# Batch 0's lattice rows on ScalarE, and a reordered tail, in an attention and gated feed-forward layer

**Profiler page.** The page is one execution under the profiler, slowest core; times in us unless marked ns, Lnnn a source line. Parts: engine busy times, 40 slices in busy tenths (PEclk is TensorE's granted clock), DMA queues, the critical chain, the costliest instruction groups (busy, mean ns, idle before and its releaser), DMA issues.

```text
span 378.1 us, 10922 instructions
## 1 busy us (share of the span) xinstructions
PE 345.5 (91%) x4197; PEld 226.3 (60%) x4197; DVE 318.6 (84%) x536; ACT 300.8 (80%) x335; POOL 242.5 (64%) x437
## 2 busy tenths in 40 slices
PE   7759896999999999999999999999999999989692
PEld 7456453566566666656576657665656675657372
DVE  3886989789899998999989999999989878977544
ACT  1212798698889988999899888997899999999521
POOL 4432757744788668865888398857884637473632
PEclk9998999699999999999999999999999999999998
DMA  4364687876844775467745674467347731100010
GB/s 113 58 221 137 195 243 199 258 220 196 212 129 111 199 194 153 127 176 199 187 128 145 190 203 149 119 186 193 118 118 198 186 105 29 32 29 3 0 29 28
DMA packets 41305, 54.01 MB, mean 143 GB/s; under 512 B 4230, under 2 KB 35974, under 8 KB 39670
## 3 DMA queue, kind: packets, MB, share of 16 engines
q1 hardware_dynamic: 36407, 50.84, 46.9%
q10 hardware_dynamic: 4847, 2.49, 3.0%
HBM read 38.69 MB, written 14.61 MB: 141 GB/s over the span
## 4 chain that ended last, share of the span: by engine, by line
PE 48%; DVE 16%; ACT 14%; issue 11%; POOL 8%; DMA 1%; SPq 1%; POOLq 0%; DVEq 0%; ACTq 0%
PE raw L555 21%; PE side_bank L555 12%; PE sums L555 10%; ACT probs L901 8%; ACT probs L896 6%; DVE probs L1167 5%; PE side_bank L680 4%; DVE parts L1201 2%; POOL probs L1048 2%; POOL x L1090 2%; POOL x L1086 2%; DMA probs<-in_L_attn_hex_w 1%; DVE bn L1255 1%; POOL rstd L1078 1%; DVE res L1267 1%
## 5 line engine op out<-in xcount | busy, mean ns | idle before, releaser
L1167 DVE SCALAR_TENSOR_TENSOR probs<-probs,scal,raw 128x1024 f32<-128x1024 f32 x144 | 182.1, 1273 | 18.0 <-PE raw L555 17.3
L896 ACT ACTIVATE probs<-raw 128x1024 f32<-128x1024 f32 x144 | 147.5, 1024 | 28.2 <-PE raw L555 22.6
L901 ACT ACTIVATE probs<-probs 128x1024 f32<-128x1024 f32 x144 | 151.8, 1057 | 0.0
L1048 POOL TENSOR_SCALAR_AFFINE_SELECT probs<-probs 128x128 f32<-128x128 f32 x256 | 72.1, 306 | 70.3 <-ACT probs L901 68.5
L555 PE MATMUL raw<-q_stack,k_stack 72*64 72x64 bf16 (+4 forms) x1024 | 89.3, 237 | 6.5 <-DVE probs L1167 4.8
L555 PE MATMUL raw<-i_stack,j_stack 111*128 111x64 bf16 (+4 forms) x640 | 88.6, 276 | 1.6 <-ACT probs L896 1.1
L555 PEld LDWEIGHTS raw<-q_stack,k_stack 72*64 72x64 bf16 (+1 forms) x1024 | 50.2, 106 | 47.9 <-issue 20.9
L555 PE MATMUL sums<-probs,values 128*32 128x224 f32 (+3 forms) x1280 | 71.8, 347 | 1.2 <-POOL probs L1048 1.2
L555 PEld LDWEIGHTS raw<-i_stack,j_stack 111*128 111x128 bf16 (+1 forms) x640 | 46.4, 100 | 33.1 <-issue 12.0
L555 PEld LDWEIGHTS sums<-probs,values 128*32 128x32 f32 x1280 | 32.4, 110 | 30.0 <-issue 11.4
L1055 POOL TENSOR_TENSOR whole<-whole,parts 128x512 f32<-128x512 f32 x22 | 26.5, 1203 | 17.9 <-DVE parts L1201 17.9
(11 more groups left out here) (161 smaller groups left out, 397.1 us busy)
## 6 DMA issues: line engine op xcount, KB each, us to landing
q_stack<-q_rows SPq DMA_DIRECT2D x16, 288.0 KB
k_stack<-k_rows SPq DMA_DIRECT2D x16, 288.0 KB
q_stack<-q_rows SPq DMA_DIRECT2D x24, 192.0 KB
k_stack<-k_rows SPq DMA_DIRECT2D x24, 192.0 KB
i_stack<-hamming_i SPq DMA_DIRECT2D x48, 72.0 KB
i_stack<-lattice_i SPq DMA_DIRECT2D x24, 144.0 KB
i_stack<-hamming_i SPq DMA_DIRECT2D x24, 144.0 KB
i_stack<-lattice_i SPq DMA_DIRECT2D x15, 216.0 KB
```

The lines of the kernel that those rows point to most:

```text
L896: nc.scalar.activation(pair_probs(t), raw[:, t % PSUM_PAIRS, :].rearrange("p (u i) -> p u i", u=2), ACT.Tanh).then_inc(tanh_done, 1)
L901: nc.scalar.activation(pair_probs(t), pair_probs(t), ACT.Exp).then_inc(exp_done, 1)
L1048: last = nc.gpsimd.affine_select(out=block, in_=block, compare_op=ALU.is_ge, fill=0.0, base=SQUARE, pattern=[[0, 2], [1, SQUARE]], channel ...
L1167: v.scalar_tensor_tensor(out=o, in0=o, scalar=scal[:, 2:3], in1=raw[:, t % PSUM_PAIRS, :].rearrange("p (u i) -> p u i", u=2), op0=ALU.mult ...
```

**Old kernel.**

| | before |
|---|---|
| median of 3 runs (lowest, highest) | 380.03 us (379.89, 381.11) |
| the profiled execution | 379.88 us |
| its span | 378.1 us |
| granted clock of TensorE, mean share | 0.983 |
| PE busy | 345.5 us, 91% |
| DVE busy | 318.6 us, 84% |
| ACT busy | 300.8 us, 80% |
| POOL busy | 242.5 us, 64% |
| chain that ended last, by engine | PE 48%, DVE 16%, ACT 14%, issue 11%, POOL 8% |

**Task.**

```python
# attention, per batch
q, k, v = split_heads(x @ qkv_w.T)
scores = alpha * tanh((q @ k.T) / beta)
soft_bits = tanh(x @ hex_w.T)
scores += sigmoid(lam) * (soft_bits @ soft_bits.T) / 2          # hamming
hexc = tanh(x @ q6_w.T)
scores += einsum('bid,hde,bje->bhij', hexc, Mh, hexc) / 6 * (2 * sigmoid(scale))   # lattice
scores = where(causal, scores, -inf)
x = layernorm(x + (softmax(scores) @ v) @ out_w.T)
# feed-forward; x_prev is x shifted by one position
xr, xk = mu_r * x + (1 - mu_r) * x_prev, mu_k * x + (1 - mu_k) * x_prev
out = layernorm(x + sigmoid(xr @ W_r) * (square(relu(xk @ W_k)) @ W_v))
```

**Change tried.** Batch 0's lattice product becomes a unit `G0`, which ACT copies out of PSUM; ACT also makes its casts `hi` and `mid`, which DVE made before. One of the three hamming loads of batch 0 goes from SP's queue to ACT's. `square_constants` runs with POOL's first memsets and not behind batch 0's splits, and POOL there makes a mask of ones and zeros, `square_mask`, as well. On PE, `k2` goes ahead of batch 0's first scores, and 6 of 10 padding matmuls there are left out. In batch 0's period DVE's cast of batch 1's J rows and the middle cast of its Q rows go from step 0 to step 1, behind the first pair's addition. In the tail DVE multiplies the last pair's square blocks by `square_mask` in two parts, where POOL ran two selections, and the weighted sums wait for each part by itself. PE's tail products are issued half 0 first as far as they go, and one of the two padding pairs there is left out.

```diff
--- before.py
+++ after.py
@@ -73,9 +73,9 @@
 POST_UNITS = {3: ["oT0"], 6: ["oT1"], 7: ["aT"], 8: ["y"], 11: ["x1T"], 13: ["kk"], 14: ["rr"], 15: ["kv"]}
 
 AHEAD_FIRST = [3, 4, 7, 8, 9, 10, 11, 14]
-ACT_UNITS = {"k0", "F1", "F2", "kk", "rr"}
-
-FIRST_UNITS = ["xT1", "F1", "q1", "k0", "G1", "v1", "xT2", "q2", "k2", "F2"]
+ACT_UNITS = {"k0", "G0", "F1", "F2", "kk", "rr"}
+
+FIRST_UNITS = ["xT1", "F1", "q1", "k0", "G0", "v1", "xT2", "q2", "k2", "F2"]
 
 SECOND_UNITS = {1: ["G1"], 2: ["xT2"], 3: ["q2"], 4: ["k2"], 6: ["F2"], 7: ["v1"], 13: ["G2"]}
 
@@ -126,8 +126,8 @@
 
     def made(self, n, use):
 
-        if n_is(n, 0) and use == "k":
-            return self.through(-1, "k0")
+        if n_is(n, 0) and use in ("k", "G"):
+            return self.through(-1, use + "0")
         if use == "v" or n_is(n, 0) or n_is(n, 1) and use == "G":
             return self.through(n - 1, use + "1")
         return self.through(n - 2, use + "2")
@@ -217,6 +217,7 @@
         j_stack = [sb(f"j_stack{n}", [BIAS_ROWS, T], BF16) for n in range(2)]
         values = [sb(f"values{n}", [P, JB, H, 32]) for n in range(2)]
         square_values = [sb(f"square_values{n}", [P, JB, H // 2, 32]) for n in range(2)]
+        square_mask = sb("square_mask", [P, SQUARE])
         probs = sb("probs", [P, PAIR_BUFFERS, 2, T])
 
         w_nat = probs[:, 8].rearrange("p u (n c) -> p (u n) c", c=P)
@@ -315,7 +316,7 @@
 
         TAIL = ("first_sums_T", "den", "attn_first", "sums", "sums_T", "attn", "attn_T", "attn_T_out", "y", "res",
                 "bn", "aggr", "rstd", "x1", "x1_T", "x1_T_out", "kk", "rr", "relu", "kact", "sig", "kv", "gated",
-                "res2", "bn2", "aggr2", "rstd2", "final")
+                "res2", "bn2", "aggr2", "rstd2", "final", "square")
         tail = {name: sem(f"tail_{name}") for name in TAIL}
         HALVES = [(range(2 * n, 2 * n + 2), slice(2 * n, 2 * n + 2), slice(2 * n * P, (2 * n + 2) * P)) for n in range(2)]
 
@@ -427,10 +428,10 @@
             eng.dma_start(i_stack[par][0:LAT_ROWS, first:first + n],
                           level.unsqueeze(1).broadcast_to([LEVELS * NB, LEVELS, n])).then_inc(ready, 16)
 
-        def load_hamming(eng, par, ready, heads):
+        def load_hamming(eng, par, ready, heads, copies=range(LEVELS)):
 
             first, n = heads[0] * T, (heads[1] - heads[0]) * T
-            for copy in range(LEVELS):
+            for copy in copies:
                 eng.dma_start(i_stack[par][LAT_ROWS + copy:SHIFT_ROW:LEVELS, first:first + n]
                               .rearrange("e (h i) -> e h i", i=T),
                               hamming_i[par].rearrange("l e i -> (l e) i").unsqueeze(1)
@@ -505,7 +506,7 @@
                     sp.wait_ge(scr_in[kind], 16 * SCR_DMAS[kind])
                     load_stack(sp, kind, 0, first_qk, (0, 4))
                 sp.wait_ge(scr_in[G], 16 * SCR_DMAS[G])
-                load_hamming(sp, 0, first_g, (0, 4))
+                load_hamming(sp, 0, first_g, (0, 4), range(LEVELS - 1))
                 for kind in (Q, K, G):
                     load_stack(sp, kind, 0, second_in, (4, 8))
                 write_rows(1, 1, (Q,))
@@ -637,7 +638,8 @@
                 k, j = divmod(t, HALF_PAIRS)
                 s, p = divmod(j, 4)
 
-                pe.wait_ge(mask_done, PAIRS * b + last_of_group(t) + 1)
+                if not (n_is(b, B - 1) and t == PAIRS - 1):
+                    pe.wait_ge(mask_done, PAIRS * b + last_of_group(t) + 1)
                 if t == 0:
                     pe.wait_ge(dve_freed, side_units.made(b, "v"))
                     if n_is(b, 0):
@@ -647,6 +649,8 @@
                 if is_square(t):
                     squares = pair_probs(t).rearrange("p u i -> p (u i)")
                     for jb in range(JB):
+                        if n_is(b, B - 1) and t == PAIRS - 1 and jb % 2 == 0:
+                            pe.wait_ge(tail["square"], jb // 2 + 1)
                         for r in range(4):
                             at = 4 * SQUARE * jb + SQUARE * r
                             last = mm(sums[32 * r:32 * r + 32, jb * P:jb * P + SQUARE],
@@ -702,8 +706,8 @@
                     last = mm(o, w_fT[:], xT_of(b, use)[:])
                 elif use == "v1":
                     last = four(o, xT_of(b, use), wvT[:])
-                elif use in ("G1", "G2"):
-                    pe.wait_ge(act_freed, side_units.made(b + int(use[-1]), "F"))
+                elif use in ("G0", "G1", "G2"):
+                    pe.wait_ge(act_freed, side_units.made(0 if use == "G0" else b + int(use[-1]), "F"))
                     last = mm(o, lat_map[:], feats[:])
                 elif use in ("oT0", "oT1"):
                     k = int(use[-1])
@@ -803,7 +807,7 @@
             side(-1, "k0")
             busy(2)
             pe.wait_ge(s_dve0, DVE0_LATTICE)
-            side(-1, "G1")
+            side(-1, "G0")
             busy(4)
             pe.wait_ge(s_dve0, DVE0_ABS)
             mm(raw[:, 1, 0:H], ones[0:NB, 0:P], lat_abs[:]).then_inc(s_bound, 1)
@@ -813,11 +817,10 @@
             busy(4)
             side(-1, "q2")
             late_weights()
-            busy(8, raw[:, 2])
+            side(-1, "k2")
+            busy(4, raw[:, 2])
             scores(0, 0, 0)
-            side(-1, "k2")
             scores(0, 0, 1)
-            busy(2, raw[:, 2])
             side(-1, "F2")
 
             period(0, 0, False, True)
@@ -857,26 +860,43 @@
                     last = mm(tail_bank("y", half)[:, n * P:(n + 1) * P], attnT[:, n * P:(n + 1) * P], woT[:])
                 last.then_inc(tail["y"], 1)
             busy(12)
-            for half, (blocks, _, _) in enumerate(HALVES):
+            def x1_transposes(half):
+
                 pe.wait_ge(tail["x1"], half + 1)
-                transposes(tail_bank("x1_T", half), lambda n: x1[:, n, :], blocks).then_inc(tail["x1_T"], 1)
-                busy(2)
-            for half, (blocks, _, cs) in enumerate(HALVES):
+                transposes(tail_bank("x1_T", half), lambda n: x1[:, n, :], HALVES[half][0]).then_inc(tail["x1_T"], 1)
+
+            def k_product(half):
+
+                cs = HALVES[half][2]
                 pe.wait_ge(tail["x1_T_out"], half + 1)
-                now, prev = slice(cs.start + 1, cs.stop + 1), cs
                 o = tail_bank("kk", half)[:, cs]
-                mm(o, w_k_mix[0][:], x1T[:, now], stop=False)
-                mm(o, w_k_mix[1][:], x1T[:, prev], start=False).then_inc(tail["kk"], 1)
-                for n in blocks:
+                mm(o, w_k_mix[0][:], x1T[:, cs.start + 1:cs.stop + 1], stop=False)
+                mm(o, w_k_mix[1][:], x1T[:, cs], start=False).then_inc(tail["kk"], 1)
+
+            def r_products(half):
+
+                for n in HALVES[half][0]:
                     o = tail_bank("rr", half)[:, n * P:(n + 1) * P]
                     mm(o, x1T[:, 1 + n * P:1 + (n + 1) * P], w_r_mix[0][:], stop=False)
                     last = mm(o, x1T[:, n * P:(n + 1) * P], w_r_mix[1][:], start=False)
                 last.then_inc(tail["rr"], 1)
-            for half, (blocks, _, _) in enumerate(HALVES):
+
+            def v_products(half):
+
                 pe.wait_ge(tail["kact"], half + 1)
-                for n in blocks:
+                for n in HALVES[half][0]:
                     last = mm(tail_bank("kv", half)[:, n * P:(n + 1) * P], k_act[:, n * P:(n + 1) * P], w_vT[:])
                 last.then_inc(tail["kv"], 1)
+
+            x1_transposes(0)
+            busy(2)
+            k_product(0)
+            x1_transposes(1)
+            r_products(0)
+            k_product(1)
+            v_products(0)
+            r_products(1)
+            v_products(1)
 
 
         @block.scalar
@@ -903,8 +923,8 @@
             def side(b, use):
                 o = side_place(b, use)
                 act.wait_ge(act_unit, side_units.through(b, use))
-                if use == "k0":
-                    ins = nc.scalar.activation(whole[:, K, :], o, ACT.Copy)
+                if use in ("k0", "G0"):
+                    ins = nc.scalar.activation(whole[:, K if use == "k0" else G, :], o, ACT.Copy)
                 elif use in ("F1", "F2"):
                     if use == "F2":
                         act.wait_ge(lo_done[J], b + 2)
@@ -958,8 +978,12 @@
 
             act.wait_ge(act_freed, side_units.through(-1, "k0"))
             nc.scalar.activation(parts[:, K, 0, :], whole[:, K, :], ACT.Copy).then_inc(hi_done[K], 1)
-            act.wait_ge(rest_done[K], 1)
-            nc.scalar.activation(parts[:, K, 1, :], whole[:, K, :], ACT.Copy).then_inc(mid_done[K], 1)
+            side(-1, "G0")
+            act.wait_ge(act_freed, side_units.through(-1, "G0"))
+            nc.scalar.activation(parts[:, G, 0, :], whole[:, G, :], ACT.Copy).then_inc(hi_done[G], 1)
+            for kind in (K, G):
+                act.wait_ge(rest_done[kind], 1)
+                nc.scalar.activation(parts[:, kind, 1, :], whole[:, kind, :], ACT.Copy).then_inc(mid_done[kind], 1)
```

(34 more changed lines are left out.)

**Effect.** The edit saved 1.4% of the run time.

| | before | after |
|---|---|---|
| median (lowest, highest) | 379.96 us (379.54, 381.11), 4 runs | 374.8 us (374.03, 375.33), 4 runs |
| the profiled execution | 379.88 us | 374.27 us |
| its span | 378.1 us | 372.5 us |

The ratio of the times is 0.9858, 95% interval 0.9827 to 0.9889: 5.2 us faster by the medians. 374.2 us had been forecast, within 372.6 to 376.8.

The account below looks back on a forecast made before the run. The prediction took one VectorE chain to set when the scores can begin. Start 3.3 us, mask 1.2 and products' order 1.7 sum to 6.2 us, giving 373.8; with part lost in the first period 374.2 us, range 372.6 to 376.8.

Parts of the forecast that it names:

- The sum: Whole kernel: 6.2 us gained, giving 373.8 us; 374.2 us likeliest after possible losses in the first period.
- The mask: End, last pair: two VectorE multiplications of about 0.70 us each replace GpSimd's 1.16 and 1.13 us; about 1.2 us gained.
- The products' order: End, last gate: half 0's products first, its half done while TensorE still works on half 1; about 1.7 us gained.
- The chain at the start: VectorE's start: lattice copy 0.70 us and first cast 2.99 us go to ScalarE, some 0.2 us hand-over; 3.3 us counted.
- the memsets' move: Start: memsets go to GpSimd's idle time before the first casts and should cost nothing.
- What the first period keeps: First period: part of the start's 3.3 us may be lost to waits on the stacks' transfers; 374.2 us instead of 373.8.
- the rows' way through DRAM: Start, way to the bias stack: begins about 3 us earlier, so the first biases should not hold the gain back.
- The way to a slower kernel: First period: padding removed, TensorE's granted clock falls, transfers arrive no sooner; about 382 us; slower by over 0.3%: chance 0.03.

**Why the prediction was right in the sum and where its terms were not.**

**The sum.** 5.2 us were gained by the medians; the forecast, from 380.03 to 374.2 us, was 5.8. The main cause is the tail: its mask and its order of products took 3.09 us off the way from the last exp to the second half's gate (17.74 to 14.65 us) when they were the only thing changed, and nothing comes after them that could take it back. The start brought the rest: with the old tail its ratio was 0.9949 (0.992 to 0.9978), about 1.9 us.

**The mask.** About 1.2 us had been forecast from two multiplications of 0.70 us and an early start of the matmuls. The multiplications took 1.30 us together and the stretch shrank by 1.50 us. Right, and a little better than forecast.

**The products' order.** 1.7 us had been forecast, the time between VectorE's two last gates, since half 0's part on VectorE should be done while TensorE still worked on half 1. The size was right (1.58 us), the step only in part. Half 0's gate is now done at 365.67 us while TensorE works until 366.47, but VectorE's layer norm statistics of half 0 come behind it, and the second gate waits for them and not for TensorE: the two gates still begin 1.69 us apart, 1.68 before. What moved is the first gate. The products of half 0 start 0.91 us behind the first transposes in place of 1.93 (1.02 us), and its value products start 2.95 us behind that in place of 3.52 (0.57 us).

**The chain at the start.** 3.69 us (a copy of 0.70 and a cast of 2.99) were to leave VectorE's chain, with some 0.2 us of hand-over back; 3.3 us were counted, though these two make 3.5. The chain got 3.35 us shorter. Right in size. But the forecast took the 2.99 us as that cast's own price and the memsets' move as free of effect. Alone the cast costs 0.43 us. It took 2.99 because GpSimd's subtraction and memsets ran beside it, and moving the memsets alone cut it to 1.21 us and brought 1.7 to 2.4 us between executions of like clock (ratio 0.9909). With the cast on ScalarE and the memsets back at their old place the ratio was that of the changed kernel (0.9852). With the memsets moved, the tail changed and nothing on ScalarE the kernel was no slower either (ratio 0.981, beside 0.9799 for the changed kernel with its one harmful step, told below, undone). So the two moves are two cures for one overlap, and in the time the second adds nothing that these runs can show.

**What the first period keeps.** The forecast gave 3.3 us to the start, held that the rows' way through DRAM would not hold back the first bias matmuls, and set 0.4 us aside for waits on transfers. Three things set what it kept.

First, the bias matmuls did hold the gain back. In the changed kernel TensorE stands idle for 1.28 us ahead of the first of them, where before it went straight on; all ten profiles with ScalarE's part show such idle time (0.40 to 1.66 us), the four without show none, and two of the ten name the transfer of the hamming rows into their stack; that it was this transfer in the others too is likely and not shown. The shift, the column at the end of VectorE's chain, comes 3.54 us earlier, VectorE's first addition (it makes one for each pair of heads) 2.68.

Second, the change put two of VectorE's casts ahead of its second addition. From the first to the third it takes 6.40 us so and 4.38 us with the casts at their old place, at one clock; putting them back brought the kernel to a ratio of 0.9799.

Third, a cast of VectorE runs into a subtraction of GpSimd, in both kernels (2.31 us before and 1.82 after, in place of 0.44). It leaves TensorE idle for most of 62 to 65 us, and then the granted clock is down at the 1.2 GHz level for some time (65.0 to 68.4 us in the profile of after, 67.9 to 74.8 in that of before). That this stretch was shorter in the profiled execution after goes with the 1.7 us that came back there, and that is luck of the execution: with the same start and the old tail it was longer (about 64 to 74 us), and 0.98 us was left at batch 1's first addition in place of 2.74. Moving that one subtraction by two steps kept the clock up and gave a ratio of 0.9801. The order in which SyncE writes rows out had no part in this: with the rows for DRAM written out 6.5 us earlier the 13th addition still came 3.36 us behind the 12th, and the ratio did not change (0.9856).

So that 374.8 us lies so near the 374.2 forecast rests on the tail's terms, which held in size, and on a start that kept 2.53 us in the profiled execution, where 2.9 had been left to it, with losses in other places than the forecast named and with some luck.

**The way to a slower kernel.** It had been named as a falling clock after padding was removed. The clock does fall, in both kernels, in an amount that changes from one execution to the next. With padding put back at one place it fell at 40 us and not at 34, and the time was as it was (0.9861); but in another execution of the changed kernel, without that padding, it fell at 41 us too, so that the padding moved it is not shown.

With the casts back and the subtraction moved, the kernel takes 371.35 us beside 374.45 for the changed one and 379.75 for the one before; with more padding as well 370.69, which its interval does not tell apart. The reordered `k2`, the hamming load on ScalarE's queue and the padding left out at the end were not tried by themselves.

**What to carry to other kernels.**

Before a long operation is moved to another engine, compare it with the other instances of its own shape: a cast that takes 2.99 us where its fellows of the same shape take 0.4 is waiting, and its cause (here GpSimd's work at the same time) may be cheaper to move than the cast. Where two engines get in each other's way, a step earlier or later for one instruction can be worth as much as a new division of work: one subtraction moved by two steps brought the ratio to the kernel before from 0.9858 to 0.9801. Where an operand takes a way through DRAM, work that is done sooner may only wait longer for it: look at what the next engine waits for before counting the gain. A gain at the start of a kernel has to pass what follows; follow one kind of instruction through both traces and see at which one the gain is lost, and judge the tail and the start apart. Where the clock differs between executions, compare those of like clock.

**What the runs showed of the hardware.**

VectorE's fp32 to bf16 cast of 128x512 from SBUF takes 0.39 to 0.43 us alone and up to 2.98 us beside GpSimd: 1.21 us beside one subtraction, 1.82 beside a mask and a subtraction, 2.98 beside a subtraction and two memsets of 0.92 us in a row. Over the 14 profiles every such cast that took over 0.5 us ended 0.28 to 0.36 us after an instruction of GpSimd that ran beside it, and those that began while GpSimd stood still took at most 0.43 us, even where an instruction of GpSimd began during them. The copy of the same size out of PSUM took 0.68 to 0.69 us with GpSimd's work beside it and without, and ScalarE's casts took 0.63 us with GpSimd's subtractions beside them. VectorE's subtraction of this size takes 0.69 us alone and beside memsets, but 1.53 us beside GpSimd's subtraction (at 15.7 us before, 15.5 us after), so the chain at the start still holds such an overlap. The Trainium skill says on the page "SBUF — State Buffer", section "SBUF: two separate sides", that VectorE and GpSimd share a pair of ports as an exclusive lock, held for a whole instruction, and that ScalarE has its own. The trace agrees, and goes further: the 2.98 us cast, begun at 19.19 us, ended at 22.17, about 0.3 us after the second memset, so it let several of GpSimd's instructions go by and not one only.

The granted clock differs from execution to execution of one program, and most of the spread goes with it: in 45 executions of the kernel before, those with a mean of 0.963 took 382.65 to 383.96 us and those with 0.982 to 0.984 took 378.55 to 380.05. It fell behind times in which TensorE was idle, as near 63 us (busy for 0.69 of 3 us), and stayed up there in the run in which TensorE had more work (2.06 of 3 us). The Trainium skill's page "TensorE: Matmul & The Clock Gate", section "HAM oscillation — how this bites in real kernels", says that idle gaps throttle the clock again; the trace agrees in that the clock fell behind idle time, but why one execution stays at the lower level for 3.4 us and the next for 6.8 is not shown by any run here.
